# A state-space block with routed experts: queue order, chunk 0's sums, the weight split and the places of all work

## What was changed

In the start, the store of B and C's rows and their first three broadcast loads come ahead of the selector, gate bias and b2 loads, and the w2 load comes behind the loads of step 0. Chunk 0's products are written singly and each is added by TensorE, so GpSimd makes no additions there; the other chunks keep their groups. The casts of the split weights go to ScalarE and the subtractions to GpSimd. For chunk 0 the B and C matmul writes another bank, so the step-size matmul does not wait for the row copy, and the Exp table is loaded ahead. The shared experts' second product follows their silu at once. The places of everything in a step and at the end are set from new tables. The gate's diagonal has one buffer instead of two.

```diff
-Z_AT = (15, 17, 18, 21, 24, 26, 28, 30, 32, 34, 38, 42, 44)
-S_AT = (17, 18, 19, 34, 36, 37, 39, 41, 43, 45, 47, 49, 51)
-G_AT = (0, 0, 35, 37, 39, 41, 43, 45, 47, 49, 51, 53, 55)
-Z_END = (16, 18, 20, 22, 23, 25, 26, 28, 29, 30, 31, 32, 33)
-S_LATE = (17, 19, 21, 23, 24, 32, 33, 34, 35, 36, 37, 38, 39)
-G_LATE = (0, 0, 31, 32, 33, 34, 35, 36, 37, 38, 39, 40, 41)
-S_END = (17, 19, 21, 23, 24, 25, 26, 28, 29, 30, 31, 32, 33)
-G_END = (0, 0, 23, 25, 26, 27, 28, 29, 30, 31, 32, 33, 34)
+Z_AT = (14, 17, 19, 21, 24, 26, 28, 31, 33, 35, 38, 42, 44)
+S_AT = (18, 19, 23, 35, 37, 39, 37, 46, 45, 44, 48, 50, 54)
+G_AT = (29, 29, 36, 37, 38, 40, 42, 45, 47, 49, 51, 53, 55)
+Z_LATE = (14, 15, 17, 23, 23, 24, 27, 30, 31, 33, 33, 37, 40)
+S_LATE = (19, 25, 22, 27, 27, 31, 33, 33, 37, 37, 38, 37, 41)
+G_LATE = (25, 27, 31, 32, 33, 34, 35, 36, 37, 38, 39, 41, 42)
+Z_LAST = (17, 17, 19, 22, 23, 24, 25, 27, 28, 29, 30, 31, 33)
+S_LAST = (17, 20, 20, 24, 24, 27, 26, 29, 28, 30, 34, 33, 34)
+G_LAST = (17, 20, 23, 25, 26, 27, 28, 29, 30, 31, 32, 35, 36)
+SUMS = (22, 23, 30, 33, 34)
+FIRST_SUMS = tuple(2 * n + 3 for n in range(NS))
-POOL_LAG = 5
+POOL_LAG = 7
...
             load_x(2)
+            save_rows(0)
+            for i in range(PAIRS):
+                spread(0, i)
             sp.wait_ge(selp, 2)
...
                 rows(b2_rows[E * g:E * g + E, :], b2, ab_in)
-            save_rows(0)
-            for i in range(PAIRS):
-                spread(0, i)
-            rows(w2_sb[:, 0:JR, :], ...)
...
                     for i in range(PAIRS - 1):
                         spread(c + 1, i)
+                if c == 0:
+                    rows(w2_sb[:, 0:JR, :], ...)
...
+def groups(k):
+    return GROUPS if k else SINGLE
...
+            def split_low(q):
+                lo, part, whole = ((w1_lo, w1_m, w1_all), (w3_lo, w3_m, w3_all))[q]
+                pool.wait_ge(whi_ready, q + 1)
+                pool.tensor_tensor(lo[:, :], whole, part, ALU.subtract).then_inc(wsplit_ready, 1)
+            def split_high(q):
+                hi, part = ((w1_hi, w1_m), (w3_hi, w3_m))[q]
+                act.wait_ge(whi_ready, q + 1)
+                act.activation(hi[:, :], part, ACT.Copy).then_inc(wsplit_ready, 1)
-            def split_weights(q):
-                hi, lo, part, whole = ((w1_hi, w1_lo, w1_m, w1_all), (w3_hi, w3_lo, w3_m, w3_all))[q]
-                dve.wait_ge(whi_ready, q + 1)
-                dve.tensor_copy(hi[:, :], part)
-                dve.tensor_tensor(lo[:, :], whole, part, ALU.subtract).then_inc(wsplit_ready, 1)
...
             conv_silu(0)
+            load_table(ACT.Exp)
+            act.activation(a_exp[:, :], alog_sb[:, :], ACT.Exp).then_inc(aexp_ready, 1)
             copy_rows(0)
             softplus_ends(0)
             softplus_exp(0)
-            act.activation(a_exp[:, :], alog_sb[:, :], ACT.Exp).then_inc(aexp_ready, 1)
             softplus_log(0)
+            load_table(ACT.Exp)
...
             def step_sizes(k):
-                pe.wait_ge(rows_ready, k + 1)
+                if k:
+                    pe.wait_ge(rows_ready, k + 1)
+                else:
+                    pe.wait_ge(xc_ready, 1)
...
-                pe.matmul(misc[0:2 * NS, :], proj_t[:, 0:2 * NS], xc[:, k % 2, :], start=True, stop=True)\
+                to = misc if k else r_bank
+                pe.matmul(to[0:2 * NS, :], proj_t[:, 0:2 * NS], xc[:, k % 2, :], start=True, stop=True)\
```

More of the change, by code:

```diff
@@ new lines @@
+Z_LAST = (17, 17, 19, 22, 23, 24, 25, 27, 28, 29, 30, 31, 33)
+S_LAST = (17, 20, 20, 24, 24, 27, 26, 29, 28, 30, 34, 33, 34)
+G_LAST = (17, 20, 23, 25, 26, 27, 28, 29, 30, 31, 32, 35, 36)
+AHEAD = dict(x_stats=2)
+PREP = dict(xn1=2, xn1_t=4, h_t=4, conv_1=7, conv_2=8, conv_3=8, conv_silu=9, bc=10, rows=10, sizes=13, ends=14,
+            softplus=19, miss=21, log=22, base=22, l_zero=23, dt=24, decay_1=25, decay_2=28, decay_3=28, decay_4=29,
+            decay_5=31)
+DECAYS = dict(decay_1=(0, 3), decay_2=(3, 6), decay_3=(6, 9), decay_4=(9, 12), decay_5=(12, 14))
@@ new lines @@
+LAST_HEAD = dict(route_exp=15, route_1=14, route_2=16, route_3=16, route_5=17, route_t=19, route_out=21, weight=22,
+                 bias=23, out_1=37, out_sum=42, out_2=37)
+MOMENTS = 4
+TAIL = 4
+SILU_TABLE = 3
+TIMES = {}
+for _names, _lo, _off in ((AHEAD, 2, -2), (PREP, 1, -1), (SCAN, 0, 0), (HEAD, 0, 1)):
+    for _name, _h in _names.items():
+        TIMES[_name] = {}
+        for _k in range(_lo, NCH):
+            if _names is HEAD and _k >= FAST:
+                _h = (LATE if _k == FAST else LAST_HEAD).get(_name, HEAD[_name])
+            elif _name == "x2_start":
+                _h = SCAN[_name] if _k else FIRST_START
+            TIMES[_name][HALF * (_k + _off) + _h] = _k
@@ L135, with tile_back, group_of, sums_before @@
 LAST_OUT = {_k: next(_kq for _kq in reversed(OUT_ORDER) if _kq[0] == _k) for _k in range(NCH)}
+def tile_back(k, q, n):
+    g = JA * k + q - n
+    return g // JA, g % JA
 def slot_of(k, q):
     return q if q < SHARED else SHARED + routed(k, q) % RRING
-def group_of(n):
-    for i, g in enumerate(GROUPS):
+SUM_TIME = {}
+for _k in range(NCH):
+    for _i, _h in enumerate(SUMS if _k else FIRST_SUMS):
+        SUM_TIME.setdefault(HALF * _k + _h, []).append((_k, _i))
+def groups(k):
+    return GROUPS if k else SINGLE
+def group_of(k, n):
+    for i, g in enumerate(groups(k)):
         if n in g:
             return i, g.index(n)
-def adds_before(i):
-    return sum(len(g) - 1 for g in GROUPS[:i])
+def sums_before(k, i):
+    return sum(len(groups(a)) for a in range(k)) + i
+def sum_back(k, i, n):
+    i -= n
+    while i < 0:
+        k -= 1
+        i += len(groups(k))
+    return k, i
+def adds_before(k, i):
+    return sum(len(g) - 1 for a in range(k) for g in groups(a)) + sum(len(g) - 1 for g in groups(k)[:i])
 def adaln_kernel(nc, x, conv_w, conv_b, xdt_w, dt_w, dt_b, b_w, c_w, a_log, d_par, gate_w, gate_b,
@@ L401, in _ @@
                 rows(b2_rows[E * g:E * g + E, :], b2, ab_in)
-            save_rows(0)
-            for i in range(PAIRS):
-                spread(0, i)
-            rows(w2_sb[:, 0:JR, :], w2.rearrange("e h d -> (e h) d").rearrange("(k p) d -> p k d", p=P), w2_in)
-            rows(w2_sb[:, JR, :], sw2[0:P, :], w2_in)
-            rows(w2_sb[0:LAST, JR + 1, :], sw2[P:H, :], w2_in)
             for c in range(STEPS):
-                prep, scan, head, experts = stages(c)
+                prep, scan, experts = c < NCH - 1, c < NCH, c >= 2
                 if scan:
@@ L419, in _ @@
                         spread(c + 1, i)
+                if c == 0:
+                    rows(w2_sb[:, 0:JR, :], w2.rearrange("e h d -> (e h) d").rearrange("(k p) d -> p k d", p=P), w2_in)
+                    rows(w2_sb[:, JR, :], sw2[0:P, :], w2_in)
+                    rows(w2_sb[0:LAST, JR + 1, :], sw2[P:H, :], w2_in)
                 if experts:
@@ L519, in weigh @@
                     .then_inc(hg_pool, 1)
+            def split_low(q):
+                lo, part, whole = ((w1_lo, w1_m, w1_all), (w3_lo, w3_m, w3_all))[q]
+                pool.wait_ge(whi_ready, q + 1)
+                pool.tensor_tensor(lo[:, :], whole, part, ALU.subtract).then_inc(wsplit_ready, 1)
             step_base(0)
[L522 to L537, removed]
+            for t in range(END):
+                c, h = divmod(t, HALF)
+                ahead, head = c + 2 < NCH, 1 <= c <= NCH
+                if h == TAIL and (ahead or head):
+                    if ahead:
+                        pool.wait_ge(xn1, c + 2)
+                    norm_tail(c + 3, 0 if ahead else 1, 2 if head else 1)
+                if h % 2 and c < NCH:
+                    product(c, h // 2)
+                for tile_of in V_TIME.get(t - 1, ()):
+                    weigh(*tile_of)
+                if (k := due("low", t)) is not None:
+                    h2_low(k)
+                if (k := due("base", t)) is not None:
+                    step_base(k)
+                if t in (9, 17):
+                    split_low(t // 16)
         @block.scalar
@@ new lines, in _ @@
+            for t in range(END):
+                c, h = divmod(t, HALF)
+                for k, i in SUM_TIME.get(t, ()):
+                    if i == len(groups(k)) - 1 or k == 0:
+                        residual_add(k, i)
+                if (k := due("xn1_t", t)) is not None:
+                    pe.wait_ge(xn1, k + 1)
+                    pe.wait_ge(dt_ready, k)
+                    if k >= 4:
+                        pe.wait_ge(out_ready, k - 3)
+                    tok_to_feat(misc, xn[:, 0, :, :]).then_inc(xnT1, 1)
+                if (k := due("xn2_t", t)) is not None:
+                    pe.wait_ge(xn2, k + 1)
+                    pe.wait_ge(x2_done, k + 1)
+                    tok_to_feat(x2_bank, xn[:, 1, :, :]).then_inc(xnT2, 1)
+                if (k := due("logits", t)) is not None:
+                    pe.wait_ge(h2_ready, k + 1)
+                    for s in range(SUB):
```

(101 more changed lines are left out.)

351 lines of the change are left out of this document (116 added, 235 removed).

## What the kernel has to compute

```python
h = layernorm(x) * (1 + ca) + sa                      # x: (4, 1024, 128)
x = x + ga * attn(h)
h = layernorm(x) * (1 + cb) + sb
x = x + gb * ffn(h)

def attn(x):                                          # D = 128, 16 states
    xc = silu(causal_conv4(x) + conv_b)
    dt = softplus(xc @ x_proj_dt_w.T @ dt_proj_w.T + dt_b)
    B, C = xc @ B_w.T, xc @ C_w.T
    h_t = exp(dt * A) * h_(t-1) + dt * B_t * xc       # A = -exp(A_log), per state
    return sum_n(h_t * C_t) + D_param * xc

def ffn(x):                                           # 8 experts, H = 176, top 2, and one shared expert
    scores = softmax(x @ gate_w.T); idx = top_k(scores + gate_b, 2)
    hid = silu((x @ w1 + b1) * (x @ w3 + b3))
    return sum_e(rw_e * (hid_e @ w2_e + b2_e)) + shared(x)
```

## Baseline

| what | us |
|---|---|
| median of 3 runs | 562.46 |
| the profiled execution, its time | 562.29 |
| its span | 560.4 |
| TensorE busy (share of the span) | 431.0 (77%) |
| VectorE busy | 447.4 (80%) |
| ScalarE busy | 365.3 (65%) |
| GpSimd busy | 373.5 (67%) |
| first scan instruction starts / last starts | 34.44 / 486.50 |
| VectorE, weight split in chunk 0 (two casts of 0.96, two subtractions of 1.80) | 5.52 |
| ScalarE, one table load | 1.28 |
| GpSimd, one product or one addition of a state | 1.31 / 1.29 |

### Its profile

The page is one execution under the profiler, slowest core; times in us unless marked ns, Lnnn a source line. Parts: engine busy times, 40 slices in busy tenths (PEclk is TensorE's granted clock), DMA queues, the critical chain, the costliest instruction groups (busy, mean ns, idle before and its releaser), DMA issues.

```text
span 560.4 us, 6426 instructions
## 1 busy us (share of the span) xinstructions
PE 431.0 (77%) x1634; PEld 245.1 (44%) x1634; DVE 447.4 (80%) x847; ACT 365.3 (65%) x625; POOL 373.5 (67%) x415
## 2 busy tenths in 40 slices
PE   4202414968799879988898889888989898997997
PEld 3000313644455534555464536354545445643543
DVE  2569989699988999798979997999799987753442
ACT  3592547389656976598667966797579545245443
POOL 2639898975699659864997689768985796411000
PEclk9999855699899999997899999999999999899999
DMA  7075674554345534444244434453444351000000
GB/s 205 7 267 176 196 213 174 185 171 156 114 150 180 160 153 151 138 166 153 112 167 158 176 144 151 154 166 115 158 178 148 130 175 64 19 2 19 0 1 19
DMA packets 32328, 75.24 MB, mean 134 GB/s; under 512 B 3268, under 2 KB 15508, under 8 KB 32292
## 3 DMA queue, kind: packets, MB, share of 16 engines
q1 hardware_dynamic: 31916, 74.81, 39.7%
q10 hardware_dynamic: 376, 0.03, 0.1%
HBM read 72.16 MB, written 2.62 MB: 133 GB/s over the span
## 4 chain that ended last, share of the span: by engine, by line
PE 33%; ACT 20%; issue 12%; POOL 10%; DVE 9%; DVEq 0%; POOLq 0%; ACTq 0%
ACT decay L610 8%; PE y_bank L848 8%; PE x_bank L781 4%; ACT L557 3%; ACT work L618 3%; PE p_bank L816 3%; DVE h_s L1095 3%; PE r_bank L836 3%; PE p_bank L820 3%; ACT xn L551 2%; PE p_bank L824 2%; PE p_bank L817 2%; POOL r L445 2%; PE p_bank L825 2%; PE p_bank L826 2%
## 5 line engine op out<-in xcount | busy, mean ns | idle before, releaser
L498 POOL TENSOR_TENSOR hc<-h_s,c_all 128x512 f32<-128x512 f32 x88 | 115.3, 1310 | 28.1 <-DVE h_s L1095 28.1
L502 POOL TENSOR_TENSOR acc<-acc,hc 128x512 f32<-128x512 f32 x88 | 113.3, 1288 | 6.9
L1104 DVE SCALAR_TENSOR_TENSOR work<-p_bank,vec,work 128x512 f32<-128x512 f32 (+1 forms) x104 | 77.2, 743 | 45.8 <-ACT work L618 43.3
L848 PE MATMUL y_bank<-work,w_sb 128*128 128x512 f32 (+1 forms) x208 | 113.4, 636 | 0.0
L618 ACT ACTIVATE work<-p_bank,vec 128x512 f32<-128x512 f32 (+1 forms) x104 | 70.7, 679 | 64.4 <-PE p_bank L820 63.9
L1084 DVE TENSOR_TENSOR in_bank<-u_bank,b_all 128x512 f32<-128x512 f32 x128 | 88.3, 690 | 5.8 <-DMA b_all<-bc_scratch 4.6
L610 ACT ACTIVATE decay<-dt_sb,a_neg 128x512 f32<-128x512 f32 x128 | 81.4, 712 | 14.3 <-DVE dt_sb L1011 14.3
L1095 DVE TENSOR_TENSOR_SCAN h_s<-decay,carry,in_bank 128x512 f32<-128x512 f32 x64 | 81.5, 1274 | 0.7
L816 PE MATMUL p_bank<-h_hi,w_hi 128*128 128x512 f32 (+1 forms) x104 | 63.1, 607 | 20.6 <-ACT work L618 20.2
L1095 DVE TENSOR_TENSOR_SCAN h_s<-decay,in_bank 128x512 f32<-128x512 f32 x64 | 77.7, 1215 | 0.9
L1113 DVE TENSOR_TENSOR work<-r_bank,work 128x512 f32<-128x512 f32 x70 | 47.6, 680 | 24.4 <-issue 12.0
(11 more groups left out here) (151 smaller groups left out, 677.5 us busy)
## 6 DMA issues: line engine op xcount, KB each, us to landing
b_all<-bc_scratch SPq DMA_DIRECT2D x64, 512.0 KB, 4.1
c_all<-bc_scratch SPq DMA_DIRECT2D x64, 512.0 KB, 3.9
x_sb<-in_L_attn_x_dram SPq DMA_DIRECT2D x8, 256.0 KB, 4.6
out_dram<-v SPq DMA_DIRECT2D x8, 256.0 KB, 2.4
work<-in_L_ffn_w_dram SPq DMA_DIRECT2D x2, 704.0 KB, 5.2
w_sb<-in_L_ffn_w_dram SPq DMA_DIRECT2D x1, 704.0 KB, 9.7
bc_scratch<-bc_rows SPq DMA_DIRECT2D x8, 64.0 KB, 4.3
decay<-in_L_wmod_dram SPq DMA_DIRECT2D x1, 384.0 KB, 3.7
```

The lines of the kernel that those rows point to most:

```text
L498: pool.tensor_tensor(hc[:, t % 2, :], h, c_all[:, slot(k, n), :], ALU.mult).then_inc(cmul, 1)
L502: pool.tensor_tensor(a, a, hc[:, t % 2, :], ALU.add).then_inc(acc_step, 1)
L848: pe.matmul(y_bank[:, :], w2_sb[0:m, j, :], hg[0:m, slot_of(k, q), :], start=first, stop=last)\
L1104: dve.scalar_tensor_tensor(z_sb[0:m, g % ZRING, :], p1_bank[0:m, :], vec[0:m, B1 + j:B1 + j + 1], u3[0:m, g % 2, :], ALU.add, ALU.mult).th ...
```

## Timing with the edit

Faster: a run takes 2.9% less time than it did.

The changed kernel takes 548.06 us (median of 4 runs, 547.05 to 550.25) against 562.52 us before; the two medians are 14.5 us apart, which is 2.6%. The ratio of the fast runs, by which all kernels are compared here, is 0.9711 with a 95% interval of 0.9668 to 0.9754, so 2.9% less. The profiled execution is one of 547.41 us with a span of 545.4 us, 15.0 us shorter than the span before.

What follows compares the result with a forecast made beforehand. VectorE was taken to bound the start and chunk 0, VectorE and TensorE (88% each) the middle, TensorE the tail. 562.5 - 5.5 (start) - 7 (chunk 0) - 5 (middle) - 2 (tail) = 543 us, 8 in 10 between 532 and 552.

Steps and rivals of the forecast that it cites:

- Start: rows first in the queue, step size earlier: Before the first scan: B should land near 24 us and the first product start near 28 us, not 33.71; 5.5 us gained.
- Chunk 0: VectorE freed of 5.5 us of weight split: Chunk 0's scan: VectorE keeps about 41.6 us of work; the stretch takes 43 us instead of 49.9, counted as 7 us.
- Chunk 0: TensorE has room for sixteen sums: Chunk 0's scan: TensorE can take the sixteen sums there; no separate gain was given.
- Middle: more even places: Six middle chunks: more even places save some of VectorE's 27.1 us wait for the hidden tiles' first factor; 5 us.
- End: experts of chunk 6 laid anew: Tail behind the last scan: starting chunk 6's experts earlier gains 2 us, as TensorE has only 7 us of gaps.
- The strongest way to slower: Middle chunks: new places add VectorE waits, 3 us in each of six, ending at 568 us; chance of slower 0.03.

## Looking back

### Why the prediction was right or wrong

The forecast was 543 us with a range of 532 to 552; measured were 548.1 us. The direction and the range held, but the mechanism did so only in part. One term of four, 7 us in chunk 0, gave nothing; the stretch took 0.5 us more. The sum is only 5 us too low because two others, the middle and the end, gave 3.5 us more than forecast, which was luck as far as the size goes.

The main cause of the gain is the new places of the work within a step and at the end. With all places put back and every other part of the change kept, the kernel took 0.9945 of the time before (0.9911 to 0.9978) against 0.9711 (0.9668 to 0.9754) with them: the places bring 2.3 of 2.9 points, about 13 us, and all the rest about 3 us. The profiled spans, 560.4, 556.5 and 545.4 us, divide the gain 11.1 to 3.9.

- **Start: rows first in the queue, step size earlier, 5.5 us forecast.** The first scan started 5.0 us earlier, at 29.48 instead of 34.44 us, and the first product waited for the step size and no longer for the rows, as forecast. Nearly all of it is the queue's order: the step size came only 0.4 us earlier, since two VectorE instructions in its chain took 1.74 and 2.71 us beside GpSimd's work, 0.92 and 0.70 before. And the term is not worth its size at the end. With the queue's order put back alone the first scan started 5.5 us later and chunk 1's only 1.2 us later, since VectorE then waited 2.0 us instead of 6.25 us for the tap, the first of the four products of chunk 1's convolution, which ScalarE writes.
- **Chunk 0: VectorE freed of 5.5 us of weight split, one or two us idle left, 7 us forecast.** This is the step that failed. The busy time was forecast well (41.6 us, measured 42.3), the idle time was not: 8.0 us (50.35 - 42.31) instead of one or two, and the stretch took 50.35 us against 49.88 before. VectorE stood 6.25 us for ScalarE's tap. In the kernel before the tap was written by 46.06 us and VectorE came to it at 47.97, with both parts of the split done. The busy time holds a second loss: a cast of 0.21 us took 3.24 us behind one of GpSimd's new subtractions, so that this cast and three small instructions behind it took 5.10 us, as before the change (5.29), and not 1.97 as with the split put back. With the split alone put back on VectorE the stretch was 48.21 us, shorter than with it moved away, and the kernel 0.9696 of the time before against 0.9711, no difference. With the convolution's steps moved two states later VectorE waited 3.78 us at the tap, spent 3.58 us in the cast and waited 2.57 us for the step size, 49.76 us in all; moving one place does not release the gain.
- **Chunk 0: TensorE has room for sixteen sums.** It had, busy 26.9 of 50.35 us, but room is not order. The first sums stand ahead of the transposes of chunk 1's norm, which started 2.7 us after ScalarE had written the norm, and the tap needs them. With the split put back on VectorE, and so no part of it on ScalarE, ScalarE waited 1.84 us for these transposes and the tap was no earlier. What the sums behind the transposes would bring stays open.
- **Middle: more even places, 5 us forecast in six chunks.** 5.9 us were measured, from 346.5 to 340.6 us; four further kernels with the same places there took 341.8 to 345.0 us, so the profiled gain is at the upper end. The stated reason, the hidden tiles' wait for their first factor, is borne out: 27.1 us fell to 4.9 us. With all places put back they took 348.8 us, so the places bring more here, 8.2 us, than the 5.9 us by which the two kernels differ. It is not the table of the tiles alone that does it. With the tables of the tiles put back alone these chunks took 357.1 us and the kernel was as slow as before (0.9994); with the places of the rest of the step put back alone, 352.1 us (0.9871). Much of the freed time was spent again: in a new wait of the router for its exponential, 12.7 us, behind table loads that ScalarE did not have there before, and in 6.35 us by which the same VectorE instructions took longer than with all places put back. The forecast's reading that two engines are at 88% there was of a stretch without chunk 1 and with chunk 7; in chunks 1 to 6 TensorE was busy 293.3 of 346.5 us, 85%.
- **End: experts of chunk 6 laid anew, 2 us forecast.** Chunk 7's scan stretch went from 55.65 to 52.12 us, and what follows its last scan from 73.90 to 72.82, 4.6 us together. The gain was looked for in the tail, where TensorE had 7 us of gaps, but most of it came in the stretch ahead of it. With the tables of chunk 6's experts alone put back that stretch took 56.79 us and the tail 69.75, and the kernel 0.9816 of the time before. The reason given, an earlier start of chunk 6's experts, does not hold: the new tables move their work out of chunk 7's scan and into the tail. With the old tables TensorE runs 195 instructions in the scan stretch and 230 in the tail, with the new ones 181 and 242, and that took 4.7 us off the one and put 3.1 us on the other.
- **The strongest way to slower, waits of 3 us in each middle chunk from badly laid places**, did not come about in the changed kernel, but it is a real mechanism of this kernel: with the old tables of the expert tiles among the new places of the rest, chunks 1 to 6 took 16.4 us more than in the changed kernel, 2.7 us a chunk (in a profiled run 2.9 us above its kernel's median).

What stays open is how the gain of the places divides between shorter waits at full clock and less time lost at a lowered one. Chunk by chunk against the kernel with all places put back the middle gained 0.0, 2.7, -0.9, 4.9, 0.8 and 0.7 us; the 4.9 us are in chunk 4, where the kernel with the old places had a granted clock of 0.92 and the changed one 0.97. In chunks 5 and 6, at 0.97 to 1.00, only 1.4 us are left, but chunk 2's 2.7 us stand at 0.97 in both. No kept trace has both kernels at the same clock in every chunk.

### What to carry to other kernels

Time taken off the busiest engine counts only if its next instruction is ready: look in the trace for what comes behind the removed work and when its input is written, here a tap that came at 43.7 us, and at 44.0 us when the work was back on VectorE. Moving work can also put a new instruction ahead of what another engine waits for, as the sums on TensorE did. An earlier start is subject to the same question, since a chain on another engine can hold the second chunk where it was. In a software pipeline with fixed orders the places are one design: one half of a good set was 16 us worse than the whole in chunks 1 to 6 and no better than the old one, the other half 11 us worse, so such tables are to be changed and timed together.

### What the runs showed of the hardware

A cast of 24 x 128 elements on VectorE took 3.24 and 3.58 us when GpSimd's subtraction of 128 x 1584 elements (3.55 and 3.54 us) was running, and 0.19 to 0.21 us when GpSimd ran nothing beside it; it ended within 0.1 us of the subtraction both times. So this cast was held for as long as the other instruction ran. Not every VectorE instruction is: a product and a scan that ran within GpSimd's second subtraction (62.22 to 65.75 us) took 0.70 and 1.22 us, as elsewhere. Nor does it need a long partner: beside products of 1.3 us the cast took 1.18 to 1.31 us.

ScalarE was busy 296.6 us instead of 259.7 in chunks 1 to 6. The silu places now fall between exponentials, and the table loads of 1.283 us in that stretch rose from 24 to 53, 37 us of loads. The kernel is faster in spite of them, but they were not free: two of them stand right ahead of the exponential for which VectorE waits 2.1 us in each chunk. The Trainium skill (ScalarE: Activation LUTs, section "What ACT_TABLE_LOAD costs") gives about 1283 ns for the load, which the trace matches; it adds a drain of about 1380 ns for every switch, and the trace differs there: the load at 163.53 us starts 0.02 us behind the end of the instruction before it, and the next one starts 0.01 us behind its end.

The runs of the kernel before divide by their mean granted clock: 561.3 to 562.8 us in the runs at 0.944 and 0.945, 565.5 to 568.1 us in those at 0.934 or below (three chips), and 561.4 to 564.9 us in between. The kernel with all places put back does so too: 558.3 and 558.4 us at 0.945, 561.3 to 562.3 us at 0.930 to 0.933, 562.7 us at 0.939. Compared at like clock it is 4 to 5 us faster than before, by these runs, rather than 3. The four runs of the changed kernel show no such order: 547.05 us at 0.928 and 548.71 us at 0.950.
